# A two-layer perceiver: the branch on the mask turned round, and key splits moved between the units

### What is the reference?

```python
x = x + xattn0(layernorm(x), ctx, mask)   # 16 heads of 8, 128 queries, 2048 keys, batch 2
x = x + attn0(layernorm(x))               # causal latent attention over the 128 rows
x = x + W[idx] @ layernorm(x) + b[idx]    # idx = argmax of the logits with noise
x = x + xattn1(layernorm(x), ctx)         # as xattn0, no mask, with an output bias
x = x + attn1(layernorm(x))               # causal self-attention
x = x + moe(layernorm(x))                 # 16 experts, 4 of them used, and a shared one
```

### Which lines change?

The branch asks `entries < 1` instead of `entries > 0`, so that the form without masks stands first in the program. All of TensorE's program from the first cross attention to the end now stands in `from_cross(masked)`, which is emitted once in each arm. `K_LATE[0]` goes from 1 to 4: GpSimd writes unit 0's `m_rows` first, and makes one split behind the `m_rows` of each of units 0 to 3.

```diff
-K_LATE = (1, 4)
+K_LATE = (4, 4)
...
+            def from_cross(masked):
+
+                cross(0, masked)
+                self_attention(0)
...
+                cross(1, False)
+                self_attention(1)
+                transpose_xn("n5")
...
+                down(FB - 1, False, True).then_inc(S("down_done"), 1)
+
             pe.wait_ge(S("flag"), 1)
-
             entries = pe.value_load(flag_i[0:1, 0:1], min_val=0, max_val=P * B * SK)
-            with pe.If(entries > 0):
-                cross(0, True)
+            with pe.If(entries < 1):
+                from_cross(False)
             with pe.Else():
-                cross(0, False)
-            self_attention(0)
...
-            down(FB - 1, False, True).then_inc(S("down_done"), 1)
+                from_cross(True)
```

More of the change, by code:

```diff
@@ L1557, in _, with inner, weights, down @@
             mm(bank[0:1, 2, 0:1], flag_f[:, 2:3], ones_col, start=False).then_inc(S("flag_sum"), 1)
+            def from_cross(masked):
+                cross(0, masked)
+                self_attention(0)
+                pe.wait_ge(S("att"), 2)
+                early_k(1, 0)
+                pe.wait_ge(S("v_copied"), 8 + 2)
+                early_k(1, 1)
+                half_turn("n2a", bank[:, 0, 0:P])
+                keep_clock(5, 2)
+                pe.wait_ge(S("in_sel"), 32)
+                half_ff("n2a", 0, 1)
+                for c in range(2, 4):
+                    prep_v(1, c)
+                half_turn("n2b", bank[:, 0, P:2 * P])
+                keep_clock(5, 2)
+                half_ff("n2b", 1, 4)
+                half_turn("n3a", bank[:, 0, 0:P])
+                keep_clock(5, 2)
+                half_query(0, 1)
+                early_k(1, 2)
+                pe.wait_ge(S("q_split"), 2)
+                half_place()
+                half_turn("n3b", bank[:, 6, 0:P])
+                early_k(1, 3)
+                cross(1, False)
+                self_attention(1)
+                transpose_xn("n5")
+                keep_clock(7, 2)
+                pe.wait_ge(S("norm_xnT"), turns("n5"))
+                for b in range(B):
+                    mm(bank[:, 1, b * E:(b + 1) * E], xnT[:, b * P:(b + 1) * P], B_("router", E))
+                mm(bank[:, 1, 64:64 + E], ones_row, R_("ebias", E)).then_inc(S("r_logits"), 1)
+                pe.wait_ge(S("in_M"), 48)
+                def inner(f):
+                    if f == 4:
+                        pe.wait_ge(S("r_biased"), 1)
+                    elif f == 8:
+                        pe.wait_ge(S("f_inner"), 2)
+                    o = bank[:, f_bank(f), :]
+                    for k, c in (("gate", 0), ("up", 256)):
+                        w = wM[:, PK_M[k] + f * P:PK_M[k] + (f + 1) * P]
+                        last = mm(o[:, c:c + 256], w, xnT[:, :])
+                    last.then_inc(S("f_done"), 1)
+                def weights(k):
+                    pe.wait_ge(S("f_inner"), (3, 4, 1, 6)[k])
+                    for i in range(2):
+                        last = mm(bank[:, r_bank(k), i * 256:(i + 1) * 256],
+                                  rep[:, (2 * k + i) * P:(2 * k + i + 1) * P], combT[:, :])
+                    last.then_inc(S("rep_done"), 1)
+                def down(f, first, final):
+                    if first:
+                        pe.wait_ge(S("f_inner"), 8)
+                    if f < 2:
+                        pe.wait_ge(S("f_scaled"), f + 1)
+                    elif f < FB:
+                        pe.wait_ge(S("f_scaled2"), f - 1)
+                    else:
+                        pe.wait_ge(S("f_inner"), FB1)
+                    for b in range(B):
+                        last = mm(bank[:, b, 0:P], f_h[:, f, b * P:(b + 1) * P],
+                                  wM[:, PK_M["down"] + f * P:PK_M["down"] + (f + 1) * P], start=first, stop=final)
+                    return last
+                for f in range(8):
+                    inner(f)
+                pe.wait_ge(S("comb"), 1)
+                pe.wait_ge(S("f_inner"), 1)
+                for b in range(B):
+                    last = mm(bank[0:PARTS * E, 3, b * P:(b + 1) * P], comb_parts[:, b, :, :].rearrange("p s e -> p (s e)"),
+                              ident_b[:, :])
+                last.then_inc(S("combT_p"), 1)
+                inner(8)
+                pe.wait_ge(S("combT"), 1)
+                for k in range(FB // 2):
+                    weights(k)
+                down(FB, True, False)
+                for f in (0, 2, 3, 1, 4, 5, 6):
+                    down(f, False, False)
+                down(FB - 1, False, True).then_inc(S("down_done"), 1)
@@ L1643, in _ @@
-            down(FB, True, False)
-            for f in (0, 2, 3, 1, 4, 5, 6):
-                down(f, False, False)
-            down(FB - 1, False, True).then_inc(S("down_done"), 1)
+                from_cross(True)
 def constants():
```

### What does the profiler show before the change?

The page is one execution under the profiler, slowest core; times in us unless marked ns, Lnnn a source line. Parts: engine busy times, 40 slices in busy tenths (PEclk is TensorE's granted clock), DMA queues, the critical chain, the costliest instruction groups (busy, mean ns, idle before and its releaser), DMA issues.

```text
span 310.5 us, 10358 instructions
## 1 busy us (share of the span) xinstructions
PE 290.0 (93%) x4350; PEld 187.5 (60%) x4354; DVE 226.8 (73%) x376; ACT 210.2 (68%) x453; POOL 69.9 (23%) x139
## 2 busy tenths in 40 slices
PE   6949689999999999989999899999999998999996
PEld 5534456666667667444464666676676675436675
DVE  4855437999999999356267989999999990653583
ACT  7852347989989898742545689898898988143250
POOL 5504950002010100352021577100101002020001
PEclk9996958999999999999999999999999999999999
DMA  7954301453222255043300014522222100000000
GB/s 261 411 187 114 127 0 52 148 197 98 82 75 78 81 153 194 2 173 106 102 32 0 3 53 158 178 80 81 75 78 78 55 3 2 2 1 2 2 0 17
DMA packets 10738, 27.49 MB, mean 89 GB/s; under 512 B 2193, under 2 KB 3313, under 8 KB 10306
## 3 DMA queue, kind: packets, MB, share of 16 engines
q1 hardware_dynamic: 10640, 26.77, 26.0%
q10 hardware_dynamic: 50, 0.03, 0.0%
HBM read 20.37 MB, written 6.42 MB: 86 GB/s over the span
## 4 chain that ended last, share of the span: by engine, by line
PE 73%; DVE 12%; ACT 5%; POOL 5%; issue 4%; ACTq 0%; DVEq 0%; POOLq 0%
PE bank L1092 71%; DVE mx L842 6%; ACT probs L546 1%; POOL k_rest L408 1%; POOL kparts L413 1%; DVE s_neg L901 1%; POOL m_rows L426 1%; POOL kparts L411 1%; POOL kparts L406 1%; DVE st L751 1%; PE bank L1462 0%; DVE xn L770 0%; ACT kpair L674 0%; ACT L660 0%; ACT L658 0%
## 5 line engine op out<-in xcount | busy, mean ns | idle before, releaser
L842 DVE TENSOR_REDUCE mx<-bank 128x2 f32<-128x1024 f32 x128 | 153.1, 1222 | 26.8 <-PE bank L1092 23.1
L546 ACT ACTIVATE probs<-bank 128x512 f32<-128x512 f32 x256 | 139.4, 595 | 21.5 <-PE bank L1092 17.4
L1092 PE MATMUL bank<-q_exp,kpair 64*128 64x128 bf16 x1024 | 86.1, 220 | 1.5 <-ACT probs L546 0.8
L1092 PE MATMUL bank<-probs,v_all 128*9 128x128 f32 x2048 | 80.8, 276 | 1.1 <-ACT probs L546 1.0
L1092 PE MATMUL bank<-kpair,q_rows 64*128 64x512 bf16 x256 | 75.3, 392 | 4.9 <-issue 4.9
L1092 PEld LDWEIGHTS bank<-q_exp,kpair 64*128 64x128 bf16 x1024 | 56.3, 95 | 31.4 <-ACT probs L546 12.7
L1092 PEld LDWEIGHTS bank<-probs,v_all 128*9 128x9 f32 x2048 | 43.4, 90 | 17.4 <-ACT probs L546 4.0
L426 POOL CAST m_rows<-negm 128x2 bf16<-128x2 f32 x32 | 7.1, 221 | 132.9 <-DVE negm L849 132.9
L1092 PEld LDWEIGHTS bank<-kpair,q_rows 64*128 64x128 bf16 x256 | 23.0, 94 | 10.1 <-issue 8.0
L483 ACT ACTIVATE v_all<-bank 128x512 f32<-128x512 f32 (+1 forms) x20 | 10.6, 537 | 11.5 <-PE bank L1092 11.4
L617 ACT ACTIVATE s_sb<-bank 128x512 f32<-128x512 f32 x16 | 8.3, 603 | 11.9 <-PE bank L1092 11.9
(11 more groups left out here) (232 smaller groups left out, 362.6 us busy)
## 6 DMA issues: line engine op xcount, KB each, us to landing
k_scratch<-kparts SPq DMA_DIRECT2D x24, 256.0 KB, 2.9
kpair<-k_scratch SPq DMA_DIRECT2D x62, 96.0 KB
kpair<-k_scratch SPq DMA_DIRECT2D x62, 64.0 KB
ctxT_s<-in_ctxT SPq DMA_DIRECT2D x4, 512.0 KB, 8.1
mask_s<-in_mask SPq DMA_DIRECT2D x2, 1024.0 KB, 8.6
kpair<-k_scratch SPq DMA_DIRECT2D x62, 32.0 KB
wM<-in_packM SPq DMA_DIRECT2D x1, 1728.0 KB, 6.9
wB<-in_packB SPq DMA_DIRECT2D x1, 599.0 KB, 6.5
```

The source lines that it names most:

```text
L546: act.activation(probs[:, j % 4, :], bank[:, 4 + j % 2, :], ACT.Exp).then_inc(S("exp_done"), 1)
L842: V.tensor_reduce(mx[n % 2][:, w, :], bank[:, 2 * (w % 2):2 * (w % 2) + 2, :], AX.X, ALU.max) \
L1092: return T.matmul(out_, lhsT=lhsT, rhs=rhs, start=start, stop=stop, **kw)
```

### How fast was the old version?

| | |
|---|---|
| time, median of 3 runs | 312.15 us (312.01 to 312.88) |
| the profiled execution | 312.34 us, span 310.5 us |
| granted TensorE clock, mean | 0.973 |
| TensorE busy | 290.0 us (93%) |
| VectorE, ScalarE, GpSimd busy | 226.8, 210.2, 69.9 us |
| chain that ended last | PE 73%, DVE 12%, ACT 5%, POOL 5%, issue 4% |
| one split of 512 keys on GpSimd, start to start | 3.89 us (31.30 to 35.19) |
| TensorE's last product of the ramp ahead of unit 0 | ends at 36.33 |
| SyncE's register load: from one transfer issued to the next | 1.04 us (115.73 to 116.77) |
| last addition (VectorE) starts, end of span | 307.67, 310.5 |

### Did it help?

New time over old: 0.9636, so faster.

The changed kernel takes 300.71 us (300.37 to 302.27) beside 312.33 us for the kernel before: ratio 0.9636, 95% interval 0.9599 to 0.9673. The profiled execution took 300.95 us with a span of 298.8 us, and its mean granted clock is 1.000, against 0.973 before.

A forecast was written before the change was run, and what follows sets the result against it. The prediction took TensorE to set the pace in the first layer's opening. Branch 2.5, wait 3.2 and clock 3.0 sum to 8.7 us; less 0.6 for the end jump, this gave 304.0 us, range 301.5 to 308.0.

The forecast's parts named there:

- the gap at the branch: After the flag is written, TensorE issues nothing for 4.67 us; the change was to give back 2.5 us.
- the wait behind GpSimd's three splits: Ahead of unit 0's query rows, TensorE's 3.17 us stand was to go, with rows written by about 32.7.
- The fall-through: At the branch, running on without the jump was to leave about 2.2 of the 4.67 us.
- The jump at the end: TensorE jumping over the masked form at the end, beside last additions and output transfer, was to cost 0.6 us.
- The strongest contrary case: Splits between units hold back four rows by about 1.2 us each; part of a 314 us outcome, slower given 0.03.
- The half clock in the units: Half clock behind the stand ahead of unit 0 was to go with that stand, giving back 3.0 us.
- the pair of units 1 and 2: Units 1 to 2 took 7.84 us against 5.47 later; full clock was to give back 2.4 us.
- the rest: The stretch before units 1 to 2, likewise stretched by half clock, was to give back 0.6 us.

### Why was the prediction wrong?

**The main cause.** The kernel became 11.6 us faster because one stand of TensorE went and another shrank to a quarter, and each had cost more than its length, since TensorE ran at half clock (granted 0.50, 1.2 GHz) behind it. The stand at the branch was 4.67 us and is 1.16, which gives back 3.5 us and 2.1 us of half clock behind it. The wait for the first unit's rows was 3.17 us and is nothing, which gives back 3.3 us (0.16 of it because products now overlap there) and 3.3 us of half clock. With the splits moved alone the kernel took 306.29 us, with the branch changed alone 307.93 us, against 312.49.

**Which way and where: right.** Faster was forecast, through the gap at the branch and the wait behind GpSimd's three splits, and the time came from these two places. The forecast of 304.0 us, with a range of 301.5 to 308.0, was too cautious: 300.71 us was measured.

**The step that failed: half clock was counted behind one stand only.** The prediction took 3.0 us for the clock in units 0 to 3 and, without a reason, nothing for the stretch between the branch and unit 0. There the granted clock had been 0.50 from 24 to 28 us, after TensorE's 4.67 us without work, and that stretch shrank from 12.29 to 10.18 us when the stand went. These 2.1 us are the largest miss. From the branch's first product to unit 0's it took 12.33 us with the splits moved and the old branch kept, and 10.03 in the changed kernel. With the branch changed and the splits put back, this work again ran at a granted clock of 1.00 and took 10.19 us until the wait for the rows began, so nothing that GpSimd does explains it. The size is that of one execution: in four executions with the old branch the half clock behind it cost 1.4 to 2.7 us.

**The fall-through was taken for 2.2 us and is 1.2.** The prediction estimated, from SyncE's register load of 1.04 us, that 2.2 of the 4.67 us would be left. Load and comparison together leave 1.16 us, and the jump was the rest, 3.5 us. That was found again with the branch turned but both forms joined after the first cross attention: TensorE stood 3.59 us at the join, where it loads no register, and the kernel took 305.73 us. The Trainium skill says in "Runtime: NRT & Kernel Launch", section "Instruction fetch mechanics", that prefetch is purely sequential and that a taken branch out of the pages at hand waits for a fetch by DMA of the target's page. The traces agree as far as they go. In each of the five stands at which TensorE jumped (four at the branch, 4.43 to 5.00 us, and the one at the join) a DMA queue for instructions moved one packet of 0.02 MB, and in the three at which it fell through (1.16 to 1.25 us) there was no such packet. In all five TensorE's next product came 2.5 to 3.0 us behind that packet. What fills that time, and whose instructions the packet holds, no run here shows.

**The jump at the end was charged 0.6 us and costs nothing that shows.** From the last addition to the end of the span it was 2.83 us before and is 2.79 after. The time of an execution outside its span was 1.8 to 1.9 us before and is 1.9 to 2.2 after, so little can be hidden there either: 0.1 us by the medians.

**The wait for the rows: right.** The prediction said that rows written ahead of all key splits would be there before TensorE needs them. The 3.17 us are gone in full, and the splits fit between the units: behind each of them GpSimd waited 1.3 us or more for the next maximum. The strongest contrary case, rows held back by about 1.2 us in four units, did not come.

**The half clock in the units: right, slightly small, and made up otherwise.** 3.0 us were forecast and 3.3 measured. Of these the forecast gave 2.4 to the pair of units 1 and 2, taking 5.47 us, the pace of a later pair, for theirs; their own at full clock is 5.92, so that pair gave back 1.9 us and the rest 1.4, where 0.6 was forecast. That the sum came out close is in part luck. The cause was shown by itself: with 14 products whose results nobody reads put into the old wait, and nothing else changed, units 0 to 3 ran at a granted clock of 1.00, took 21.67 us instead of 24.94, and the kernel took 309.07 us against 312.19. The Trainium skill says in "TensorE: Matmul & The Clock Gate", section "Part 1: The HAM clock gate (the "warmup" mystery)", that the clock has a state of 1.2 GHz after idling and one of 2.4 GHz when busy. This case's windows agree: the eight products after the join took 2.09 us at 0.50 and 1.14 us at 1.00.

**The sum of the misses.** Clock before unit 0 2.1, jump 1.0, end jump 0.6, clock in the units 0.3, wait 0.1, less 0.5 us by which the flag was written later in this execution: 3.6 us beyond the 8.1 us forecast, which makes the 11.7 us of the spans.

### What carries over to other kernels?

Where TensorE sets the pace, price a stand twice: its length, and the slower work behind it. Here every stand of 3.17 us or more inside the program was followed by a granted clock of 0.50, and none of 1.44 us or less was. With products put into the wait of 3.17 us, the clock stayed at 1.00. Read the granted clock after every such stand, not only after the one that the change is about. A conditional whose likely form follows directly, and which is never joined again, paid 1.16 us here for its register load and comparison; turning it without duplicating the later program moved 3.6 us and the half clock behind it to the join. And when one wait is removed, ask what fixed work stands behind it: without the moved splits, the wait for unit 0's rows grew from 3.17 to 4.11 us.

### What did the runs show of the hardware?

- A taken jump over the masked form cost TensorE 3.2 to 3.8 us in five executions: 4.43 to 5.00 us at the branch, less the 1.16 to 1.25 us without the jump, and 3.59 at the join. Passing a whole program (4.70 us in all) lies within what passing one cross attention took (4.43, 4.67 and 5.00).
- In each of these five stands a DMA queue for instructions moved one packet of 0.02 MB; there was none in the three executions that fell through.
- Loading the flag and comparing it costs TensorE 1.16 to 1.25 us when it falls through.
- The wait of 3.17 us was followed by half clock that cost 3.3 us more, one of 4.11 us by 3.5 us more; the stands at the branch, 4.43 to 5.00 us, by 1.4 to 2.7 us more. The longer stand was not the one with the dearer clock behind it, and the same stand was followed by more or less half clock from one execution to the next.
